# Rerouting the turning transfers to SyncE in an eight-core RWKV and BitNet macaron block: ring of 11 weight units, first three down units by blocks

## The diff under test

SyncE issues all transposes, in its loop over the weight units, each at the release of a given unit: hq at the last three units of a gu phase, xq and xn at unit 4 of dn0, 3 of gu1 and 11 of kvr. The ring has 11 buffers. In dn, the first three units are taken subtile by subtile (24 matmuls for one subtile, then 24 for the next) and not unit by unit. The recurrence has 4 slots beside dn1 and 6 in gu0. VectorE's wait for xn comes 16 steps of its generator later. The maxima of the last two of the eight column blocks of the hidden values are taken one by one, and the quantising of a hidden subtile has one small operation fewer ahead of its first long pass.

```diff
--- before.py
+++ after.py
@@ -35,6 +35,7 @@
     def __init__(self, nc, ctx, name, table):
         self.sem = ctx.enter_context(nc.semaphore(name))
         self.n = 0
+        self.whole = name in table
         self.at = table.setdefault(name, {})
 
     def tick(self, key=None, by=1):
@@ -44,7 +45,7 @@
         return self.sem
 
     def val(self, key):
-        return self.at.get(key, 1)
+        return self.at[key] if self.whole else self.at.get(key, 1)
 
 
 def build_pass(table, T, C, II):
@@ -58,14 +59,15 @@
     NST = NIW * NSUB
     ND = 8
     NJ = NIC // ND
-    NW = 8
+    NW = 11
+    NFIRST = 3
     UB = 4096
     XW = TT + 16
-    KD = 5
+    KD = 4
     NSLOT = NCT + 2
 
     SLOT_FIRST = {0: 0, 1: 2, 2: 5, 3: 8, 4: 11, 5: 14, 6: 17, 7: 20, 8: 23, 9: 26}
-    SLOT_LATER = {5: 0, 6: 5, 7: 10, 8: 15, 9: 19}
+    SLOT_LATER = {4: 0, 5: 5, 6: 10, 7: 15, 8: 20, 9: 24}
 
     nc = bass.Bass("TRN2", target_bir_lowering=False, dynamic_dma_scratch_size=1024)
 
@@ -136,9 +138,9 @@
         gsc = [sbt(f"gsc{f}", [P, NSUB]) for f in range(2)]
         usc = [sbt(f"usc{f}", [P, NSUB]) for f in range(2)]
         dsc = [sbt(f"dsc{f}", [P, NSUB]) for f in range(2)]
-        hm = sbt("hm", [P, NSUB, NIW // 2])
+        hm = sbt("hm", [P, NSUB, NIW // 2 + 1])
         ha = sbt("ha", [P, NSUB])
-        hr = sbt("hr", [P, NSUB])
+        wkd = sbt("wkd", [P, 1])
         hs = sbt("hs", [P, NSUB])
         xs = sbt("xs", [P, NSUB, C])
         xqT = sbt("xqT", [P, NCT, TT], F16)
@@ -250,8 +252,44 @@
                 e.wait_ge(po.sem, po.val(("cast", a)))
                 e.dma_start(scr_a[a, :, :], atb[a % 2][:]).then_inc(at_st[a % 2].tick(a, 16), 16)
 
+            def turn_xq(f, t):
+                for sub in range(NSUB):
+                    e.wait_ge(dv.sem, dv.val(("xq", f, t, sub)))
+                    e.dma_start_transpose(ap3(xqT, sub * P, NCT, TT, P), xq[sub][:]
+                                          ).then_inc(xqT_in[sub].tick((f, t), 16), 16)
+
+            def turn_xn(t):
+                for sub in range(NSUB):
+                    e.wait_ge(dv.sem, dv.val(("xn", t, sub)))
+                    e.dma_start_transpose(ap3(xnT, 16 + sub * P, NCT, XW, P), xn[sub][:]
+                                          ).then_inc(xnT_in[sub].tick(t, 16), 16)
+
+            def turn_hq(f, t, sub):
+                e.wait_ge(dv.sem, dv.val(("hq", f, t, sub)))
+                e.dma_start_transpose(ap3(hqT, sub * P, NIC, TT, P), ap2(hbuf, sub * II, II)
+                                      ).then_inc(hqT_in[sub].tick((f, t), 16), 16)
+
 
             def after(ph, t, k):
+                if ph in ("gu0", "gu1"):
+                    f = int(ph == "gu1")
+                    if k == 2 * NIW - 3:
+                        turn_hq(f, t, 0)
+                    if k == 2 * NIW - 2:
+                        turn_hq(f, t, 1)
+                    if k == 2 * NIW - 1:
+                        turn_hq(f, t, 2)
+                        turn_hq(f, t, 3)
+                if ph == "dn0" and t >= 1 and k == 4:
+                    turn_xq(1, t - 1)
+                if ph == "wo" and t == NT - 1 and k == 3:
+                    turn_xq(1, t)
+                if ph == "dn0" and t == 0 and k == ND - 1:
+                    turn_xn(0)
+                if ph == "gu1" and t + 1 < NT and k == 3:
+                    turn_xn(t + 1)
+                if ph == "kvr" and t + 1 < NT and k == 11:
+                    turn_xq(0, t + 1)
                 if ph == "gu0" and t == 0:
                     if k == 0:
                         cast_load(0)
@@ -299,15 +337,19 @@
 
 
             e.wait_ge(dv.sem, dv.val("prep"))
+            turn_xq(0, 0)
             for n, (ph, t, k) in enumerate(units):
                 if n >= NW:
                     e.wait_ge(pe.sem, pe.val(("unit", n - NW)))
                     after(*units[n - NW])
-                if ph == "kvr" and t == 0 and k == 0:
-                    for i in range(2):
-                        e.wait_ge(at_st[i].sem, at_st[i].val(14 + i))
+                if ph in ("kvr", "wo") and t == 0:
+                    a = k + (12 if ph == "wo" else 0)
+                    e.wait_ge(at_st[a % 2].sem, at_st[a % 2].val(a))
                 dst = ring[n % NW] if ph in ("kvr", "wo") else ring8[n % NW]
                 e.dma_start(dst[:], unit_src(ph, k)).then_inc(w_in[n % NW].tick(n, 16), 16)
+            for n in range(len(units) - NW, len(units)):
+                e.wait_ge(pe.sem, pe.val(("unit", n)))
+                after(*units[n])
             e.wait_ge(dv.sem, dv.val(("dev", 1, NT - 1, NSUB - 1)))
             e.dma_start(x_rows(out, NT - 1), xs[:]).then_inc(x_st.tick(("out", NT - 1), 16), 16)
             e.wait_ge(x_st.sem, x_st.val(("out", NT - 1)))
...
@@ -422,12 +447,6 @@
                     gate_free[n % 4] = dv.val(("h", f, t, n))
                     if side is not None:
                         side(n)
-                    if n == NST - 2:
-                        turn_hq(f, t, 0)
-                for sub in range(1, NSUB):
-                    turn_hq(f, t, sub)
-
-            turn_xq(0, 0)
             for r in range(NT + 1):
                 s0 = KD if r >= 2 else 0
                 starts = SLOT_LATER if r >= 2 else SLOT_FIRST
@@ -444,15 +463,7 @@
                     for i in range(s0, NCT + 1):
                         wkv_slot(r - 1, i)
                 if r >= 1:
-                    turn_xq(1, r - 1)
-
-                    def xn_side(n):
-                        if n == 6:
-                            turn_xn(r)
-
-                    gu(1, r - 1, xn_side if r < NT else None)
-                elif r < NT:
-                    turn_xn(r)
+                    gu(1, r - 1)
                 if r < NT:
                     for m in range(3):
                         for dch in range(NCT):
@@ -460,8 +471,6 @@
                             e.activation(ap2(kvr_sb[m], dch * TT, TT), psum((m * NCT + dch) % 8, TT),
                                          ACT.Sigmoid if m == 2 else ACT.Copy
                                          ).then_inc(ac.tick(("kvr", r, m, dch)), 1)
-                if r + 1 < NT:
-                    turn_xq(0, r + 1)
                 if 1 <= r < NT:
                     for i in range(KD):
                         wkv_slot(r, i)
@@ -500,9 +509,11 @@
                     own()
                     e.reciprocal(winv[:, oi:oi + 1], wmean[:, oi:oi + 1]
                                  ).then_inc(dv.tick(("winv", oi)), 1)
-                    e.tensor_scalar(wk127[:, oi:oi + 1], wmean[:, oi:oi + 1],
-                                    (0.5 if oi == 2 else 1.0) / 127.0, None, ALU.mult
-                                    ).then_inc(dv.tick(), 1)
+                    if oi < 2:
+                        e.tensor_scalar(wk127[:, oi:oi + 1], wmean[:, oi:oi + 1], 1.0 / 127.0, None,
+                                        ALU.mult).then_inc(dv.tick(), 1)
+                    else:
+                        e.tensor_scalar(wkd[:], wmean[:, 2:3], 0.5, None, ALU.mult).then_inc(dv.tick(), 1)
                 b = m % 2
                 e.wait_ge(ac.sem, ac.val(("scaled", m)))
                 e.tensor_scalar(qf[b][:], wch[m % 8][:], RMAGIC, 1.0, ALU.subtract, ALU.min
@@ -603,7 +614,7 @@
                                     rstd[:, sub:sub + 1], ALU.subtract, ALU.mult
                                     ).then_inc(dv.tick(("xn", t, sub)), 1)
                     yield
-                for _ in range(14):
+                for _ in range(30):
                     yield
                 for sub in range(NSUB):
                     e.wait_ge(xnT_in[sub].sem, xnT_in[sub].val(t))
@@ -713,14 +724,13 @@
                 own()
                 e.tensor_reduce(ha[:, c], hm[:, sub, :], AXX, ALU.max).then_inc(dv.tick(), 1)
                 own()
-                e.tensor_scalar(ha[:, c], ha[:, c], 1.0e-5, None, ALU.max).then_inc(dv.tick(), 1)
-                own()
-                e.reciprocal(hr[:, c], ha[:, c]).then_inc(dv.tick(), 1)
-                e.tensor_scalar(dsc[f][:, c], ha[:, c], wk127[:, 2:3], None, ALU.mult).then_inc(dv.tick(), 1)
-                own()
-                e.tensor_scalar(hs[:, c], hr[:, c], 127.0, None, ALU.mult).then_inc(dv.tick(), 1)
+                e.tensor_scalar(ha[:, c], ha[:, c], 1.0e-5, 1.0 / 127.0, ALU.max, ALU.mult
+                                ).then_inc(dv.tick(), 1)
+                own()
+                e.reciprocal(hs[:, c], ha[:, c]).then_inc(dv.tick(), 1)
                 own()
                 e.tensor_scalar(hcol, hcol, hs[:, c], HMAGIC, ALU.mult, ALU.add).then_inc(dv.tick(), 1)
+                e.tensor_scalar(dsc[f][:, c], ha[:, c], wkd[:, 0:1], None, ALU.mult).then_inc(dv.tick(), 1)
                 own()
                 e.tensor_scalar(hcol, hcol, HMAGIC, None, ALU.subtract
                                 ).then_inc(dv.tick(("hq", f, t, sub)), 1)
@@ -735,11 +745,17 @@
```

(47 more changed lines are left out.)

## The computation

```python
# x: (8, 4096, 1024) float32
def ffn(x):                              # INNER = 4096, three ternary-quantised weights
    gate = silu(bitlinear(x, w_gate))    # act_quant: 8-bit integers, one scale a row
    up = bitlinear(x, w_up)
    return bitlinear(gate * up, w_down)  # quantised again, by each row's maximum
def attn(x):                             # RWKV
    x_prev = shift(x, 1)
    k, v, r = [lerp(x_prev, x, mix) @ W.T for mix, W in ...]
    return (sigmoid(r) * wkv(w, u, k, v)) @ Wo.T   # wkv: recurrence over the 4096 steps
x = x + 0.5 * ffn(layernorm(x))
x = x + attn(layernorm(x))
x = x + 0.5 * ffn(layernorm(x))
```

## Where the time went without the edit

| what | value |
|---|---|
| median of 3 runs | 4099.63 us (3952.07 to 4249.4) |
| profiled execution, its own time | 3964.32 us |
| its span, slowest core (eight cores) | 3962.7 us (3925.9 to 3962.7) |
| TensorE busy | 3175.7 us, 80% |
| VectorE busy | 2442.7 us, 62% |
| ScalarE busy | 907.4 us, 23% |
| granted TensorE clock, mean of the cores | 0.939 to 0.945 |
| DMA queue q1, loads and stores | 467.73 MB, 37.0% of 16 engines |
| DMA queue q10, transposes | 92.30 MB, 16.3% |
| TensorE waiting, largest sums | 226.7 us in the weight stage, 150.5 us L880 for k_sb, 67.6 us L862 for hqT |

### One profiled run, no edit

How to read it: one execution, slowest core, us unless ns; L and a number is a source line. 1 busy time by engine, 2 the same in 40 slices (tenths; PEclk the granted TensorE clock), 3 DMA queues, 4 the chain that set the end, 5 groups by cost and what they waited for, 6 DMA issues and landing times.

```text
span 3962.7 us, 41829 instructions; the slowest of 8 cores (3925.9 to 3962.7 us)
## 1 busy us (share of the span) xinstructions
PE 3175.7 (80%) x14294; PEld 1416.9 (36%) x14342; DVE 2442.7 (62%) x3719; ACT 907.4 (23%) x1036; POOL 100.8 (3%) x165
## 2 busy tenths in 40 slices
PE   0009667797999988897899889897999799997297
PEld 0004223343444433343344334343444344443143
DVE  3673269655874659454874668455974668565832
ACT  3542024112230124011320134011321123012120
POOL 0002000000000000000000000000000000000000
PEclk9999889898999999998999999898999899998699
DMA  8858652746356553747356543747355633746223
GB/s 256 274 180 279 141 144 75 138 128 154 122 132 166 124 139 108 151 137 153 105 137 161 128 138 107 153 139 150 112 138 160 138 117 120 192 108 139 80 75 85
DMA packets 479151, 562.70 MB, mean 142 GB/s; under 512 B 376032, under 2 KB 376032, under 8 KB 473824
## 3 DMA queue, kind: packets, MB, share of 16 engines
q1 hardware_dynamic: 113376, 467.73, 37.0%
q10 hardware_dynamic: 365568, 92.30, 16.3%
HBM read 398.48 MB, written 69.21 MB: 118 GB/s over the span
## 4 chain that ended last, share of the span: by engine, by line
PE 62%; DVE 21%; DMA 6%; ACTq 6%; issue 4%; ACT 1%; DVEq 0%; another core or an unknown queue 0%; SPq 0%; POOL 0%; POOLq 0%
PE psA L842 41%; PE psA L862 12%; PE psA L880 8%; ACTq L396 5%; DMA wch<-Wffn 3%; DMA hqT<-hbuf 2%; PE psA L897 1%; DVE ob L619 1%; DVE pb L649 1%; DVE qb L645 1%; DVE st L527 1%; DVE amax L546 1%; DVE hbuf L735 1%; DVE eb L623 1%; ACT wch L373 1%
## 5 line engine op out<-in xcount | busy, mean ns | idle before, releaser
L842 PE MATMUL psA<-ring,xqT 128*128 128x512 fp8e4 x8192 | 1797.5, 383 | 184.0 <-DMA xqT<-xq 70.0
L842 PEld LDWEIGHTS psA<-ring,xqT 128*128 128x128 f16 x8192 | 805.6, 99 | 1174.3 <-issue 227.9
L862 PE MATMUL psA<-ring,hqT 128*128 128x512 fp8e4 x4096 | 906.4, 384 | 90.5 <-DMA hqT<-hbuf 67.6
L420 ACT ACTIVATE gate<-psA,gsc 128x512 f32<-128x512 f32 x512 | 347.6, 687 | 1820.4 <-PE psA L842 1624.3
L735 DVE SCALAR_TENSOR_TENSOR hbuf<-psA,usc,gate 128x512 f16<-128x512 f32 x512 | 381.2, 746 | 490.4 <-PE psA L842 436.0
L862 PEld LDWEIGHTS psA<-ring,hqT 128*128 128x128 f16 x4096 | 403.7, 99 | 590.9 <-issue 120.7
L880 PE MATMUL psA<-lrp,ring 128*128 128x512 bf16 x1504 | 348.0, 392 | 178.5 <-ACT k_sb L460 150.5
L740 DVE TENSOR_REDUCE hm<-hbuf 128x1 f32<-128x1024 f16 x256 | 312.2, 1220 | 28.5 <-DVE hbuf L735 2.7
L756 DVE SCALAR_TENSOR_TENSOR xs<-psA,dsc,xs 128x1024 f32<-128x1024 f32 x64 | 80.2, 1280 | 384.8 <-PE psA L862 384.8
L880 PEld LDWEIGHTS psA<-lrp,ring 128*128 128x128 bf16 x1536 | 153.9, 101 | 372.6 <-issue 203.1
L897 PE MATMUL psA<-ring,lrp 128*128 128x512 bf16 x496 | 125.6, 412 | 99.1 <-DVE lrp L671 53.9
(11 more groups left out here) (81 smaller groups left out, 1851.3 us busy)
## 6 DMA issues: line engine op xcount, KB each, us to landing
ring<-scr_f SPq DMA_DIRECT2D x384, 512.0 KB, 4.3
ring<-scr_a SPq DMA_DIRECT2D x128, 512.0 KB, 4.8
wch<-Wffn SPq DMA_DIRECT2D x24, 2048.0 KB, 15.5
xs<-x SPq DMA_DIRECT2D x15, 2048.0 KB, 8.2
scr_x<-xs SPq DMA_DIRECT2D x15, 2048.0 KB, 8.5
xs<-scr_x SPq DMA_DIRECT2D x15, 2048.0 KB, 8.0
atf<-Watt SPq DMA_DIRECT2D x16, 1024.0 KB, 10.4
out<-xs SPq DMA_DIRECT2D x8, 2048.0 KB, 7.8
```

The costliest lines, as they stand in the source:

```text
L420: e.activation(gate[n % 4][:], psum(2 * (n % 4), IW), ACT.Silu, scale=gsc[f][:, sub:sub + 1]).then_inc(ac.tick(("gate", f, t, n)), 1)
L842: mm = e.matmul(psum(b + j, IW), ap2(xqT, ct * TT + sub * P, P), bass.AP(ring8[s], ct * IW, [[UB, P], [1, IW]]), start=(ct == 0), stop=(ct ...
L862: mm = e.matmul(psum(2 * sub + cw, 512), ap2(hqT, (k * NJ + j) * TT + sub * P, P), bass.AP(ring8[s], j * C + cw * 512, [[UB, P], [1, 512]] ...
```

## Forecast, written ahead of the run

TensorE was taken to bound a steady round, with idle gaps at phase borders. A round gains 20 + 9 - 7 = 22 us, seven rounds 154, from 3964 us to about 3810; range 3740 to 3940 us.

## Timing with the edit

New time over old: 0.9233, so faster.

| | before | after |
|---|---|---|
| median of 4 runs | 4037.22 us (3952.07 to 4249.4) | 3654.14 us (3652.02 to 3678.02) |
| profiled execution, span of the slowest core | 3962.7 us | 3650.4 us |
| TensorE busy | 3175.7 us, 80% | 3139.6 us, 86% |
| VectorE busy | 2442.7 us, 62% | 2443.6 us, 67% |
| granted TensorE clock, mean of the cores | 0.939 to 0.945 | 0.971 to 0.974 |

The time over the time before is 0.9233, with a 95% interval of 0.9154 to 0.9312. The range given ahead, 3740 to 3940 us, lies wholly above the time.

The account below looks back on a forecast made before the run.

Parts of the forecast that it names:

- The gap in kvr: In kvr TensorE idles 21.96 us for ScalarE's k_sb evictions, held up by three hq transposes; on SyncE this gap goes.
- SyncE is now held about as long as ScalarE was: From kvr unit 10 loads bunch up, xq transposes queue behind; of 30.6 us (kvr and gu0 gaps) 20 are won.
- Starvation of TensorE by a held SyncE: At each of 16 gu borders TensorE lacks weights some 20 us, 320 in all: about 4120 us; slower given 0.06.
- The gap ahead of gu0: Ahead of gu0 TensorE idles 8.59 us while VectorE runs recurrence slots; it shrinks as one 12.8 us slot leaves.
- The moved slot costs 7 us in gu0: In gu0 12.8 us more nearly fills VectorE, busy 95.63 of 119 us, costing TensorE an estimated 7 us a round.
- 9 us won in dn0: In dn0 the 11.31 us wait for the last hqT is mostly covered by 24 matmuls a subtile; 9 us won.
- loss and gain cancel: Last round loses 12.8 us to the open slot; block order and shorter quantising give back about as much, first and last phases.

## Review

### Why the prediction had the cause right and the size wrong

The main cause of the measured outcome is the issuer of the transposes. In the kernel before, ScalarE was held by the last three hq transposes of a gu phase, 32.50 us in one round, and could not move the first kvr products out of TensorE's accumulators; TensorE idled 21.61 us there and 150.5 us over seven rounds. With all issuing given back to ScalarE the kernel took 3842.98 us and not 3654.14, so 189 of the 309 us won hang on it. About half of that is contention: with ScalarE issuing and SyncE's weight loads held back while the hq transposes ran, it took 3740.69 us. With SyncE issuing but a ring of 8, 5 slots beside dn1 and the old block order, it took 3696.68 us. The time fell from 3963 to 3650 us in the profiled executions; 3810 had been forecast. The gap of that one round and the sum over the run, both in the kernel before:

```profile
2287.86 29.50 PE L880 MATMUL psA<-lrp,ring 128*128 128x512 bf16 x126 [21.61 <-ACT k_sb L460]
```
```profile
PE psA L880 <- ACT k_sb L460: 150.5, 7, 22.8
```

1. **The gap in kvr: right in cause.** The prediction said that it would go with the transposes off ScalarE. It went, all 150.5 us of it.

2. **"SyncE is now held about as long as ScalarE was": wrong, and the costliest step.** From it came the claim that loads would bunch up, xq would queue behind them, and only 20 of the 30.6 us of the kvr gap and the gu0 gap would be won. SyncE was held until 16 us behind the end of gu1, ScalarE had been held until 34.5 us behind it. The 32.50 us were taken as the price of issuing. They were the price of issuing *while the other queue loads weights*. In the trace before, in the 40 us from 2248, hqT took 13.9 us in the median to land and the loads beside it 12.9 us:

```profile
ring<-scr_a SPq DMA_DIRECT2D x6, 512.0 KB, 12.9
hqT<-hbuf ACTq DMA_TRANSPOSE x4, 13.9
```

   and in the kernel after, in the 24 us from 2476:

```profile
ring<-scr_a SPq DMA_DIRECT2D x4, 512.0 KB, 5.3
hqT<-hbuf SPq DMA_TRANSPOSE x4, 6.8
```

   One queue issues both kinds one after the other, and between two of these transposes at most one load goes out. The proof that loads of the other queue made the transposes long is the run that left the issuing with ScalarE and only held SyncE's loads until the hq transposes had landed: the three transposes took 15.94 us there, 34.76 us without the hold, and the time fell from 3842.98 to 3740.69 us. That the alternation on one queue is what keeps them short in the kernel after is inferred from this. The Trainium skill, in "DMA: Bandwidth & Descriptors", section "Issuing engines are not separate DMA queues", says that transfers of all issuing engines interleave on the same 16 DMA engines. By that rule two queues win no bandwidth, and this trace agrees: 183 GB/s in the 40 us from 2248 with two queues, 219 GB/s in the 24 us from 2476 with one. The same section calls the issuing time that a second engine saves usually small beside the transfer; for these transposes the measurement differs: one holds its issuer for 4.6 us in the median on SyncE, of 6.8 us to landing, and for 6.1 of 10.8 us on ScalarE before the change.

3. **Starvation of TensorE by a held SyncE, the forecast's way to the slow side: did not occur.** With a ring of 8, the kernel took 3653.25 us and with 11 3654.14 us, with no wait for a weight unit after the first. SyncE spent 2276 of 3650 us waiting for TensorE to free buffers, and caught up after a hold with twelve units in 22 us. The first slot of the recurrence waited 8.02 us for xqT where it had waited 33.39 us:

```profile
2531.44 0.15 DVE L628 COPY ob<-stO 128x1 f32<-128x1 f32 x1 [8.02 <-DMA xqT<-xq]
```

   The time given for this case, about 4120 us, was also added up wrong: 3964 + 320 - 154 is 4130.

4. **The gap ahead of gu0: won whole, by two parts together.** The prediction counted on losing part of it through the held SyncE. Before, it was 60.4 us in six rounds. With SyncE issuing but 5 slots beside dn1, 43.9 us of it stay; with 4 slots but ScalarE issuing, 39.0 us stay; with both parts of the change it is nil.

5. **"The moved slot costs 7 us in gu0": mis-sized.** The prediction added 12.8 us to the 95.63 us of work that VectorE had in 119 us, and took nearly full for a wait. The 12.8 us, from the start of one slot to that of the next, held waits too: VectorE is busy 93.98 us in gu0 with 5 slots there and 100.84 with 6, so a slot is 6.9 us of work. At 100.84 of 110.75 us gu0 takes 110.67 us without a gap. What the slot costs stands in wo: 1.79 + 4.07 us of waits, against 3.40 us with 5 slots, 2.5 us.

6. **9 us won in dn0: mis-sized, and not the block order's alone.** The 11.31 us were the longest of seven rounds; the mean was 46.2 / 7 = 6.6 us, gaps that the profile puts down to VectorE included, and all of it went. The prediction gave it to the block order. Either part does it: with SyncE issuing and the order undone, steady rounds have no wait, and with ScalarE issuing and the new order one wait of 1.12 us is left in seven steady rounds. The shorter quantising was in both runs, and what it does was not tried. In the kernel after the order is worth 12 us, in the first and last phases, 3665.79 against 3654.14 us.

7. **Left out: the clock.** In the round from 2381.21 us the gaps are 1.09 + 4.85 + 11.31 + 21.96 + 8.46 = 47.7 us before, less 5.9 after, 41.8 us. The round fell by 47.4. Behind a gap the matmuls are slower at first. In the 4 us behind the 8.59 us of idling the granted clock was 0.50, the level of 1.2 GHz, and single matmuls took 586 to 634 ns; later in that gu0 it was 1.00, the level of 2.4 GHz, and they took 379. The 512 matmuls of gu0 take 113.48 us there and 110.67 us behind no gap. That is 2.8 us in gu0, 2.3 in dn0 and 2.0 in kvr, less 1.2 that wo takes longer. The Trainium skill, in "TensorE: Matmul & The Clock Gate", section "What's actually happening", has activity release a throttle that is there by default; the trace agrees, with the mean clock up from 0.940 to 0.972 on this core.

The sum was 22 us for each of seven rounds, 154 us. In the traces it is 292 us between gu0 of round 1 and dn1 of round 7 (3051.9 us before, 2759.9 after). Of the 138 us that were missing, 71 are the held SyncE of steps 2 and 4 (150.5 + 60.4 us won and not 140) and 51 the slot of step 5 (waits in wo 1.6 us less and not 49 more); 17 were counted too much in dn0 (46.2 us and not 63); the 33 that are left go for the most part to the clock. Outside these rounds the forecast had loss and gain cancel; measured are 15.7 us won ahead of them, where the first dn0 waits 11.5 us and not 30.8, and 4.6 us behind, though the last wait for the recurrence grew from 53.9 to 63.9 us.

### What to carry to other kernels

How long an issue takes in a trace includes the contention of its place. Before an issue time is moved to another queue at its old price, look at what ran beside it and whether the move ends that. An engine that moves TensorE's results out of the accumulators (PSUM) should not issue transfers that hold it for microseconds; a queue whose engine mostly waits for free buffers can take them, and here needed no deeper ring for it. An engine busy for 91% of a phase need not hold up TensorE in it: VectorE did not in gu0, and its added slot cost 2.5 us behind it, in wo. That the buffers between the two level out its steps is the likely reason, and was not tested. Look at a gap in every round before it is priced: the one in dn0 went from 0 to 11.31 us.

### What the hardware showed that was not expected

The issue of a 128 x 4096 16-bit transpose is a long instruction: 3.9 to 9.7 us on SyncE, and up to 21.3 us on ScalarE with loads on the other queue. Issued by one queue in turn, the transposes land sooner, 6.8 and not 13.9 us, and so do the 512 KB loads between them, 5.3 and not 12.9 us. Not all loads do: the ten that go out behind the hold took 9.1 us in the median, and over the whole run the median of the FFN's loads was 4.3 us before and 5.7 after with the ring of 11 (4.3 with a ring of 8). None of this made TensorE wait.
